# Two-layer cross-attention: short matmul operands padded to 128 rows or columns, value matmuls of a group in two bursts

### Which function is being tuned?

```python
# layer 0 (x: B,S,C; ctx: B,512,256); layer 1 is the same without the semantic term
q, k, v, k_ip, v_ip = x @ Wq, text @ Wk, text @ Wv, ip @ Wk_ip, ip @ Wv_ip      # text = ctx[:, :77], ip = ctx[:, 77:]
text_out = softmax(q_h @ k_h.T * scale) @ v_h                                    # per head
sem = (softmax(q @ k_text.T * scale) @ text) @ ip.T * scale                      # layer 0 only, all channels
ip_out = (softmax(q_h @ k_ip_h.T * scale + 0.5 * sem) * mask) @ v_ip_h           # mask in layer 0 only
x = (merge(text_out) + merge(ip_out)) @ Wout + bout + x
```

### What was edited?

Every matmul whose contracted rows were 32 (the second part of C=160) gets 128 rows, with zeros in the rows added: `wq` and `wo` are padded in the arrays, and the tiles `x_slot`, `oT`, the tails of `o_wide`, `y_wide` and `mpart_wide` are zeroed once. The transposes of 24 or 32 columns (`turn_max`, `turn_o`, `turn_y`) take 128. The four value chunks of a group, at steps 3, 7, 10, 11 in layer 0 and 3, 4, 7, 9 in layer 1, go to steps 4, 4, 10, 10 and 3, 3, 9, 9. In layer 1 the turning of the values goes from step 12 to 14, their copy by ScalarE from 8 to 10, and VectorE's weighing from 10 to 15.

```diff
...
-PE_TURN_O, PE_TURN_VALUES, PE_Q1 = ((4, 7), (15, 12), 15)
-PE_PV = ((3, 7, 10, 11), (3, 4, 7, 9))
+PE_TURN_O, PE_TURN_VALUES, PE_Q1 = ((4, 7), (15, 14), 15)
+PE_PV = ((4, 4, 10, 10), (3, 3, 9, 9))
-ACT_TAKE, ACT_COPY, ACT_HI = ((9, 4), (10, 8), 15)
-DVE_WEIGH, DVE_FINISH, DVE_REST = ((15, 10), 1, 15)
+ACT_TAKE, ACT_COPY, ACT_HI = ((9, 4), (10, 10), 15)
+DVE_WEIGH, DVE_FINISH, DVE_REST = ((15, 15), 1, 15)
...
-        mpart = sb("mpart", [P, QT, 2, PARTS, HG], BF16)
+        mpart_wide = sb("mpart", [P, MR + P], BF16)
-        o_sb = sb("o_sb", [P, QT, NG, HG, D])
+        o_wide = sb("o_sb", [P, QT * C + P - CT])
-        y_sb = sb("y_sb", [P, QT, C])
+        y_wide = sb("y_sb", [P, QT * C + P - CT])
+        mpart = mpart_wide[:, 0:QT * MR].rearrange("p (t a b c) -> p t a b c", t=QT, a=2, b=PARTS)
+        o_sb = o_wide[:, 0:QT * C].rearrange("p (t g h d) -> p t g h d", t=QT, g=NG, h=HG)
+        y_sb = y_wide[:, 0:QT * C].rearrange("p (t c) -> p t c", t=QT)
...
-        turned_max = by_key_bank[0][0:MR, 0:S // 2].bitcast(BF16)
+        turned_max = by_key_bank[0][:, 0:S // 2].bitcast(BF16)
...
+        x_zeroed = sem("x_zeroed")
+        tails_zeroed = sem("tails_zeroed")
...
-            def load_batch(b, slot):
+            def load_batch(b, slot, first=False):
+                if first:
+                    sp.wait_ge(x_zeroed, LAYERS)
...
-            load_batch(0, 0)
+            load_batch(0, 0, True)
-                const(wq_sb[0:CT, layer, 1, :], wq[layer, P:C, :])
+                const(wq_sb[:, layer, 1, :], wq[layer, P:2 * P, :])
-                const(wo_sb[0:CT, layer, 1, :], wo[layer, P:C, :])
+                const(wo_sb[:, layer, 1, :], wo[layer, P:2 * P, :])
...
-                    mm = pe.matmul(o[:, m, :], wq_sb[0:CT, 0, 1, m * P:(m + 1) * P], x_sb[0:CT, 1, :],
+                    mm = pe.matmul(o[:, m, :], wq_sb[:, 0, 1, m * P:(m + 1) * P], x_sb[:, 1, :],
...
-                    mm = pe.matmul(o[:, t * T:(t + 1) * T], qt32[0:CT, 1, t * P:(t + 1) * P],
-                                   kt32[0:CT, 1, :], start=False, stop=True)
+                    mm = pe.matmul(o[:, t * T:(t + 1) * T], qt32[:, 1, t * P:(t + 1) * P],
+                                   kt32[:, 1, :], start=False, stop=True)
...
+            pe.wait_ge(tails_zeroed, 4)
...
-                    mm = pe.transpose(turned_max[:, t * P:(t + 1) * P],
-                                      mpart[:, t, :, :, :].rearrange("p a b c -> p (a b c)"), id_b[:, :])
+                    mm = pe.transpose(turned_max[:, t * P:(t + 1) * P], mpart_wide[:, t * MR:t * MR + P], id_b[:, :])
             def turn_o(n, layer):
...
-                for m, (c0, c1) in enumerate(((0, P), (P, C))):
+                for m in range(2):
-                        mm = pe.transpose(misc[0:c1 - c0, m * S + t * P:m * S + (t + 1) * P],
-                                          o_sb[:, t, :, :, :].rearrange("p g h d -> p (g h d)")[:, c0:c1], id_f[:, :])
+                        mm = pe.transpose(misc[:, m * S + t * P:m * S + (t + 1) * P],
+                                          o_wide[:, t * C + m * P:t * C + (m + 1) * P], id_f[:, :])
             def project_out(n, layer):
-                    for m, rows in enumerate((P, CT)):
-                        mm = pe.matmul(misc[:, t * C:(t + 1) * C], oT[0:rows, m, t * P:(t + 1) * P],
-                                       wo_sb[0:rows, layer, m, :], start=(m == 0), stop=(m == 1))
+                    for m in range(2):
+                        mm = pe.matmul(misc[:, t * C:(t + 1) * C], oT[:, m, t * P:(t + 1) * P],
+                                       wo_sb[:, layer, m, :], start=(m == 0), stop=(m == 1))
             def turn_y(n):
-                for m, (c0, c1) in enumerate(((0, P), (P, C))):
+                for m in range(2):
-                        mm = pe.transpose(misc[0:c1 - c0, m * S + t * P:m * S + (t + 1) * P], y_sb[:, t, c0:c1],
-                                          id_f[:, :])
+                        mm = pe.transpose(misc[:, m * S + t * P:m * S + (t + 1) * P],
+                                          y_wide[:, t * C + m * P:t * C + (m + 1) * P], id_f[:, :])
...
             def project_q1(n):
-                    mm = pe.matmul(o, wq_sb[0:CT, 1, 1, m * P:(m + 1) * P], yT[0:CT, 1, :],
+                    mm = pe.matmul(o, wq_sb[:, 1, 1, m * P:(m + 1) * P], yT[:, 1, :],
...
-                copy("k32", kt32[0:CT, 1, :], bank_of("krem")[0:CT, 0:T])
+                copy("k32", kt32[:, 1, :], bank_of("krem")[:, 0:T])
...
             def take_m_rows(n, g):
-                act.activation(mrow[:, :], turned_max, ACT.Copy).then_inc(m_row_out.sem, 1)
+                act.activation(mrow[:, :], turned_max[0:MR, :], ACT.Copy).then_inc(m_row_out.sem, 1)
...
         def _(dve):
+            for slot in x_slot:
+                dve.memset(slot[:, 1, :], 0.0).then_inc(x_zeroed, 1)
+            dve.memset(oT[:, 1, :], 0.0).then_inc(tails_zeroed, 1)
+            dve.memset(o_wide[:, QT * C:], 0.0).then_inc(tails_zeroed, 1)
+            dve.memset(y_wide[:, QT * C:], 0.0).then_inc(tails_zeroed, 1)
+            dve.memset(mpart_wide[:, QT * MR:], 0.0).then_inc(tails_zeroed, 1)
...
-    wq = np.zeros((LAYERS, C, 2 * P), f)
-    wq[0, :, :C] = dims_first(L0_xattn_Wq)
-    wq[1, :, :C] = dims_first(np.asarray(L1_xattn_Wq).T)
+    wq = np.zeros((LAYERS, 2 * P, 2 * P), f)
+    wq[0, :C, :C] = dims_first(L0_xattn_Wq)
+    wq[1, :C, :C] = dims_first(np.asarray(L1_xattn_Wq).T)
+    wo = np.zeros((LAYERS, 2 * P, C), f)
+    wo[0, :C] = np.asarray(L0_xattn_Wout)
+    wo[1, :C] = np.asarray(L1_xattn_Wo).T
...
-        "wo": np.stack([np.asarray(L0_xattn_Wout), np.asarray(L1_xattn_Wo).T]),
+        "wo": wo,
```

### Where does the old version spend its time?

How to read it: one execution, slowest core, us unless ns; L and a number is a source line. 1 busy time by engine, 2 the same in 40 slices (tenths; PEclk the granted TensorE clock), 3 DMA queues, 4 the chain that set the end, 5 groups by cost and what they waited for, 6 DMA issues and landing times.

```text
span 905.5 us, 22182 instructions
## 1 busy us (share of the span) xinstructions
PE 848.1 (94%) x6032; PEld 419.3 (46%) x6072; DVE 629.3 (69%) x1579; ACT 544.0 (60%) x1114; POOL 328.5 (36%) x805
## 2 busy tenths in 40 slices
PE   5999999779999988999799999999999999999996
PEld 3666666424454544445354545444434434344342
DVE  4444554478878877787678788767777777777770
ACT  1444443336766655676566666667676676766764
POOL 1333333234445343554445445523222322323221
PEclk9999999869999999999999999999999999999998
DMA  8899999953333323333433323233232222322200
GB/s 232 299 307 291 292 311 342 308 185 103 94 103 113 114 62 114 107 96 105 114 119 92 121 75 83 59 100 96 68 82 76 72 76 63 89 73 76 77 15 25
DMA packets 99193, 118.34 MB, mean 131 GB/s; under 512 B 8476, under 2 KB 79772, under 8 KB 99100
## 3 DMA queue, kind: packets, MB, share of 16 engines
q1 hardware_dynamic: 99124, 117.60, 43.1%
HBM read 61.57 MB, written 52.06 MB: 125 GB/s over the span
## 4 chain that ended last, share of the span: by engine, by line
PE 68%; issue 14%; DMA 7%; POOL 4%; DVE 2%; ACT 2%; SPq 1%; POOLq 0%; DVEq 0%; ACTq 0%
PE by_key L730 18%; PE pv_bank L748 17%; PE by_query L697 14%; PE by_key L735 8%; DMA qs<-mrow 7%; POOL probs L473 4%; PE misc L787 3%; PE pv_bank L758 2%; PE by_key L765 2%; PE misc L806 1%; ACT mrow L940 1%; PE misc L805 1%; PE misc L778 1%; DVE fused L1055 1%; DMA k_stack<-probs 1%
## 5 line engine op out<-in xcount | busy, mean ns | idle before, releaser
L927 ACT ACTIVATE probs<-by_key 128x512 f32<-128x512 f32 x440 | 252.5, 590 | 57.1 <-PE by_key L730 41.9
L730 PE MATMUL by_key<-qs,ks 120*128 120x256 bf16 x1280 | 241.0, 276 | 30.3 <-DMA qs<-mrow 23.4
L697 PE MATMUL by_query<-ks,qs 96*128 96x512 bf16 x640 | 215.0, 387 | 6.3 <-DVE mx L1055 6.1
L748 PE MATMUL pv_bank<-probs,vtile 128*32 128x256 f32 x2560 | 198.7, 390 | 1.4 <-ACT probs L927 0.9
L730 PEld LDWEIGHTS by_key<-qs,ks 120*128 120x128 bf16 x1280 | 96.3, 98 | 204.3 <-issue 49.9
L927 ACT ACTIVATE probs<-probs 128x512 f32<-128x512 f32 x200 | 116.7, 621 | 92.0 <-DVE probs L1084 92.0
L1058 DVE TENSOR_REDUCE mx<-by_query 128x2 f32<-128x870 f32 x160 | 168.9, 1055 | 0.0
L1047 DVE TENSOR_REDUCE mx<-by_query 128x2 f32<-128x154 f32 x320 | 101.0, 316 | 87.9 <-PE by_query L697 75.8
L516 POOL TENSOR_TENSOR weighed<-weighed,mask_sb 128x64 f32<-128x64 f32 x80 | 23.4, 292 | 336.0 <-DVE weighed L1068 336.0
L473 POOL TENSOR_TENSOR probs<-probs 128x512 bf16<-128x512 f32 x48 | 55.4, 1155 | 124.5 <-DVE probs L1017 124.5
L748 PEld LDWEIGHTS pv_bank<-probs,vtile 128*32 128x32 f32 x2560 | 62.0, 108 | 79.6 <-issue 72.9
(11 more groups left out here) (112 smaller groups left out, 1012.2 us busy)
## 6 DMA issues: line engine op xcount, KB each, us to landing
ks<-k_stack SPq DMA_DIRECT2D x80, 288.0 KB
k_stack<-probs SPq DMA_DIRECT2D x48, 384.0 KB, 4.7
qs<-q_stack SPq DMA_DIRECT2D x80, 144.0 KB
sem_k_dram<-probs SPq DMA_DIRECT2D x16, 384.0 KB, 4.2
k_stack<-probs SPq DMA_DIRECT2D x48, 96.0 KB, 3.5
q_stack<-probs SPq DMA_DIRECT2D x24, 192.0 KB, 2.2
q_stack<-q_parts SPq DMA_DIRECT2D x24, 192.0 KB, 2.1
sem_k_dram<-probs SPq DMA_DIRECT2D x8, 512.0 KB, 4.9
```

The source lines that it names most:

```text
L697: mm = pe.matmul(by_query_bank[j % 2][:, t, :], qs[0:MROW, g, j, t * P:(t + 1) * P], ks[0:MROW, g, j, :], start=True, stop=True)
L730: mm = pe.matmul(o[:, c * S:(c + 1) * S], ks[0:KROWS, g, j, k * P:(k + 1) * P], qs[0:KROWS, g, j, :], start=(not here or c == 0), stop=not ...
L748: mm = pe.matmul(pv_bank[VW * j:VW * (j + 1), 0:S], vtile[:, g, c, j, :], probs[:, (HG * g + j) % RING, c * S:(c + 1) * S], start=(c == 0) ...
L927: act.activation(place, src, ACT.Exp, scale=SCALE).then_inc(probs_ready.sem, 1)
```

### What were the times without the change?

| what | value |
|---|---|
| profiled execution, span | 905.5 us (runs: median 906.32) |
| TensorE matmul busy, whole span | 848.1 us (94%) |
| VectorE, ScalarE, GpSimd busy | 629.3, 544.0, 328.5 us |
| preparation, 35 to 210 us: TensorE busy, granted clock, DMA share | 163.64 of 175 us, 0.94, 0.88 |
| layer 0, 210 to 600 us: TensorE, VectorE, ScalarE busy | 361.15, 307.72, 254.99 of 390 us |
| layer 1, 600 to 900 us: TensorE, VectorE, ScalarE busy | 294.80, 211.17, 205.06 of 300 us |
| `by_key` (L730) waiting for the DMA `qs<-mrow` | 23.4 us in 27 times |
| layer 1's queries: 128-row half L805, 32-row half L806 | 10.4 and 11.1 us busy in 32 instructions each |
| layer 0's queries: 128-row half L638, 32-row half L639 | 10.4 and 11.2 us busy in 32 instructions each |
| text scores for the semantic term: L653, L655 | 6.7 and 7.6 us busy in 32 instructions each |

### What did the forecast say?

TensorE was taken to bound layer 1 (busy 294.80 of 300 us). Gross gain 57 us, less 16 and 8 us coming back in layer 1 and 8 us for DMA waits, net 25 us: 881 us, between 866 and 897.

### Did it help?

Slower: a run takes 1.2% more time than it did.

The changed kernel takes 915.94 us (median of 4 runs, 914.23 to 918.33): 1.0122 times the kernel before, 95% interval 1.009 to 1.0154. The profiled execution of after has a span of 912.4 us against 905.5.

The account below looks back on a forecast made before the run.

Parts of the forecast that it names:

- the transitions at the short `turn_max`: Layer 1: entering and leaving the short operand cost about 0.10 us each, 0.21 together, so removing them saves about 0.2 us.
- the output projection: Its 8 x 160 columns should fall from 1.83 to about 1.2 us: 0.6 us in 16 items, 10 us.
- by the same share: Query projections (43 us busy) and text scores (14.3 us) hold the same alternation of operands and should gain an estimated 15 us.
- Part comes back: Layer 1: a wait of 0.4 us (16 us) and the later values' copy, 0.2 us (8 us), cancel the groups' gain.
- The wait of the fifth `by_key` for `mrow`: Layer 1: with the value burst moved away, TensorE waits for ScalarE's copy about 0.4 us a group, 16 us.
- The gain of joining the bursts: Layer 1 loses two bursts, each saving transitions of 0.2 us in each of 40 groups.
- The late copy: Layer 1: values copied after an exponential, two `by_key` banks freed late: an estimated 0.2 us, 8 us.
- Layer 0 and the preparation: Gains of 8 us for layer 0's burst and 15 us for queries and text scores, plus projections, less 8 us.
- DMA waits: Layer 0 and the preparation: 8 us of the gain was left to these.
- The joined burst in layer 0: Layer 0 loses one value burst and its transitions: 8 us gained.
- The rival named in one sentence: Doubled bursts starve ScalarE: bank waits 1 us a group in layer 1, 0.5 in layer 0; about 909 us; slower 0.03.

### Why was the prediction wrong?

The prediction was 881 us, between 866 and 897; measured were 915.94, slower than before by about 1%.

**Main cause.** The new order of layer 1 costs more than the padding gains. In a group of layer 1 TensorE writes eight halves of the scores (`by_key`) into two banks in turn, and ScalarE empties each by an exponential; TensorE also turns VectorE's maxima into the first bank (`turn_max`), and ScalarE copies them out (`mrow`). The value bursts stand between these steps and, before, covered TensorE's waits for ScalarE. With the padding alone the kernel took 883.99 us, 0.977 times before; with the new order alone 924.66 us, 1.022 times before; with both 915.94. In layer 1 an item (five groups) took 37.56 us before, 35.87 with the padding alone and 39.56 with padding and order, so the order takes 3.69 us an item: 0.75 to 0.98 us in each ordinary group (7.66 to 7.89 us instead of 6.91) and 0.21 in the group with the output projection. About 1.9 to 2.1 us of the 3.69 come from the places of the value bursts and 1.5 to 1.7 us from the values' later copy, turning and weighing, depending on which is put back first: the changed kernel with only the latter put back took 904.48 us (38.02 us an item), with only the bursts moved to steps 4 and 7 902.22 us (37.62), with both 888.73 us (35.89).

**The gain of the padding itself was sized well, in part by luck.** 0.2 us was forecast for the transitions at the short `turn_max`; with the padding alone a group went from 7.11 to 6.91 us. The Trainium skill, "TensorEngine Tiling (Array Packing)", Key Properties, says that changing the tiling mode drains TensorE. The trace fits that, with about 0.10 us on either side of the short `turn_max`; that the short operands run in another mode, and that a drain is what they cost, no run shows. For the output projection 0.6 us was forecast, and its pace went from 1.77 to 1.09 us. But by the price used, 0.15 us per 128 columns, its 8 x 160 columns make 1.5 us and not 1.2, and two of the four transposes read as full were short ones (32 columns); from start to start the four took 0.44 us, 0.11 each. Two slips cancelled there. For the query projections and the text scores 15 us was forecast "by the same share", which would have been 19; from start to start they gained 0.67 us in each of 16 query projections and 0.54 in each of eight text scores, 15.0 us.

**The step that failed: "Part comes back", 0.6 us a group in layer 1.** It was set to cancel the gain of the 0.6 us forecast from transitions, so that layer 1's groups would gain about nothing. Measured, an item went from 37.56 to 39.56 us, 0.4 us lost a group. The wait of the fifth `by_key` for `mrow` was seen rightly, about 0.4 us forecast: it starts 0.71 us after the scores for the maxima (`by_query`) ahead of it, where 0.21 would be the pace, 0.5 us. Two things were missed.

- The same burst order uncovers a second wait. The maxima are turned into the bank of the third `by_key`, so `turn_max` waits for that `by_key`'s exponential. Before, a burst at step 4 lay between; now, in a group read from the trace, `turn_max` starts 0.71 us after the `by_key` ahead of it where 0.22 is free of waits, 0.5 us with no term in the sum. Of the 37 groups from 600 to 900 us, 36 show this wait and 31 the one for `mrow`; the kernel before shows neither there.
- The gain of joining the bursts, 0.4 us a group forecast, was not there in the order that removed the big waits. With the bursts at steps 4 and 7 and the values' work at its old steps, the two big waits are gone and an item takes 35.89 us; with four bursts, the padding alone, it takes 35.87. The transitions are saved, and the pairs of `by_key` then wait for ScalarE to free their banks (0.81 and 0.88 us for four instructions where 0.61 is free of waits).

The late copy was forecast at 0.2 us a group. Putting it back with turning and weighing gave 0.3 us (1.54 us an item), so that term was a little small.

**Layer 0 and the preparation: about 20 us forecast net, 5.2 measured.** Forecast were 8 us for a joined burst, 5 for half of the output projections and 15 for queries and text scores, less 8 for DMA waits. An undisturbed item of layer 0 (one in which no loop returns) did fall from 49.13 to 47.97 us, but layer 0 as a whole went only from 400.9 to 400.5 us (400.3 to 404.1 in the four kernels with this layer 0). The padding needs six clearing instructions on VectorE, which had no term in the sum. Six memsets alone, added to the kernel before at the same places, made it 1.0079 times as long (911.15 us) and layer 0 longer by 7.7 us in its profile, by the same second standstill of VectorE at the loop's returns. The joined burst in layer 0, forecast to gain 8 us, gained nothing: with the new order alone an item takes 49.12 us, and with padding and order 47.97 where the padding alone gives 47.50. In the preparation the first `turn_max` came 4.8 us earlier, but with the new order and short operands it came 4.2 us earlier, too; about 3 us between the batches are the padding's. For both stages the forecast left 8 us to DMA waits; in the preparation ScalarE's waits for the DMA that carries the keys away grew by 9.1 us.

**The rival named in one sentence** (doubled bursts starve ScalarE, bank waits of 1 us a group in layer 1 and 0.5 us in layer 0, 909 us) was close in layer 1: the two waits make 1.0 us, and ScalarE stood idle for 0.90 us behind a doubled burst. What it lacked is that the place of the bursts decides: at steps 4 and 7, equally long, they caused neither wait. In layer 0 its 0.5 us a group did not come. A chance of 0.03 for slower was far too small: a group writes the two `by_key` banks eight times with scores, and the sum followed one of these handovers and estimated the rest.

What stays open: the two parts of the layer 1 loss were separated as sets of steps; the copy, the turning and the weighing were not moved one by one. Why memsets ahead of a loop bring a standstill inside it was not shown, nor what moved the start of layer 0 by 4.2 us with the preparation unchanged.

### What carries over to other kernels?

Work of one engine that looks freely movable may be what covers another engine's latency. Before a burst is moved, list each instruction ahead of which it stands and what that instruction waits for; here two waits of 0.5 us were hidden by bursts of 0.57 us. Remove transitions at their source first (the padding gained 2.3% with the order untouched), and price what the remaining order covers as a change of its own.

### What did the runs show of the hardware?

- A few instructions ahead of a loop can cost 7 us inside it. At the two returns of layer 0's loop VectorE stands still for about 3 us with nothing in the profile to wait for (3.37 and 3.21 us in the kernel before). With six more memsets ahead of the loops a second standstill of 2.99 us came at another instruction of the first return, and layer 0 took 7.7 us longer. The Trainium skill, "Runtime: NRT & Kernel Launch", Instruction fetch mechanics, says that a taken branch whose target isn't in the engine's small instruction window forces a fetch by DMA before execution goes on. The place of the standstills, right behind the loop's returns, agrees; that it is a fetch was not shown by a run.
- Float32 products whose contracted rows alternate between 128 and 32 run at 1.77 us for eight of 160 columns, and at 1.09 us with zeros up to 128: more rows, 0.68 us less. The query projections went from 2.40 to 1.73 us in the same way.
- A faster TensorE can run into a transfer: with the padding a batch of the preparation took 18.6 us instead of 19.93 for six batches, and the seventh took 24.65, while ScalarE's waits for the DMA of the keys grew from 5.5 to 14.6 us.
